# Ternary feed-forward: the rounding's second operation moved from VectorE to ScalarE, ahead of the next silu

### What does this kernel compute?

```python
def _act_quant(x):
    scale = 127.0 / jnp.clip(jnp.max(jnp.abs(x), axis=-1, keepdims=True), 1e-05)
    xq = jnp.clip(jnp.round(x * scale), -128.0, 127.0) / scale
    return x + jax.lax.stop_gradient(xq - x)

def _bitlinear(x, w):
    return jnp.einsum('bsi,oi->bso', _act_quant(x), _weight_quant(w))

gate = jax.nn.silu(_bitlinear(x, w_gate))      # 128 -> 512
up = _bitlinear(x, w_up)                       # 128 -> 512
return _bitlinear(gate * up, w_down)           # 512 -> 128
```

### What does the change do?

VectorE's first rounding operation stays and now raises a semaphore of its own, `h_rounded`. The subtraction becomes an identity of ScalarE whose bias is a column that holds -12582912, set once at the start by GpSimd. In ScalarE's order it stands behind `unit_low` and ahead of the silu of batch b+1; for the last batch it stands ahead of the next attention's first copies.

```diff
+        minus_round = sb("minus_round", [P, 1])
...
+        h_rounded = sem("h_rounded")
...
+            pool.memset(minus_round[:, :], -ROUND)
...
             def bitffn(ph):
+                def whole(b, p):
+
+                    act.wait_ge(h_rounded, b + 1)
+                    act.activation(hq[:, p, :], gate[:, p, :], ACT.Identity, bias=minus_round[:, :]).then_inc(s["h"], 1)
+
                 def step(b, p, has):
                     def rest():
 
                         if 1 <= b <= UNITS:
                             unit_low(b - 1)
+                        if has(0):
+                            whole(b, p)
 
                     if has(1):
                         bit_front(ph, b + 1, 1 - p, rest)
                     else:
                         if has(0):
+                            whole(b, p)
                             copy_input("attn1", 0, 0, S_BANK[0][:, 0:P])
...
-                        m = rounded(gate[:, p, :], h0[:, p, :], p, 1)
-                        need(m)
-                        dve.tensor_scalar(hq[:, p, :], gate[:, p, :], ROUND, None, ALU.subtract).then_inc(s["h"], 1)
+                        dve.tensor_scalar(gate[:, p, :], h0[:, p, :], qscale[:, p, 1:2], ROUND, ALU.mult, ALU.add)\
+                           .then_inc(h_rounded, 1)
```

### What did one profiled run look like?

The page is one execution under the profiler, slowest core; times in us unless marked ns, Lnnn a source line. Parts: engine busy times, 40 slices in busy tenths (PEclk is TensorE's granted clock), DMA queues, the critical chain, the costliest instruction groups (busy, mean ns, idle before and its releaser), DMA issues. The chain is left out here.

```text
span 751.5 us, 16018 instructions
## 1 busy us (share of the span) xinstructions
PE 597.1 (79%) x5147; PEld 488.6 (65%) x5150; DVE 578.8 (77%) x2623; ACT 507.4 (68%) x1104; POOL 297.5 (40%) x383
## 2 busy tenths in 40 slices
PE   6589868799898777777777653545987999999998
PEld 5466523566697666666666532334985668999998
DVE  8989899788627999999999999767458884333332
ACT  7478745689546787887878732210868887877785
POOL 7744101544035676777767674220015530000000
PEclk9789989899999999999999955555999999999999
DMA  4232375732300000000000110000060000000000
GB/s 141 33 47 15 59 230 98 213 60 40 57 1 2 1 1 2 1 2 2 1 1 2 44 59 12 0 0 1 2 225 1 1 3 1 5 5 8 6 5 8
DMA packets 37154, 26.20 MB, mean 35 GB/s; under 512 B 11286, under 2 KB 30798, under 8 KB 37071
## 3 DMA queue, kind: packets, MB, share of 16 engines
q1 hardware_dynamic: 37071, 25.18, 14.1%
HBM read 19.92 MB, written 3.67 MB: 31 GB/s over the span
## 5 line engine op out<-in xcount | busy, mean ns | idle before, releaser
L2217 DVE MATCH_REPLACE8 sb_shared<-sb_v,sb_shared 128x128 f32<-128x128 f32 x512 | 135.1, 273 | 0.0
L582 POOL TENSOR_TENSOR sb_rstd<-sb_ve,sb_minus_half 128x1 f32<-128x1 f32 x48 | 27.2, 567 | 217.0 <-DVE sb_ve L1912 204.1
L2211 DVE MAX8 sb_v<-sb_shared 128x8 f32<-128x128 f32 x512 | 110.0, 276 | 0.2 <-ACT sb_shared L1662 0.2
L1137 PE MATMUL bank<-sb_w,sb_hT 128*128 128x128 f32 x512 | 71.3, 283 | 34.9 <-ACT sb_id_rep L1671 33.4
L1137 PEld LDWEIGHTS bank<-sb_w,sb_hT 128*128 128x128 f32 x512 | 64.3, 196 | 39.4 <-ACT sb_hT L1640 38.9
L1768 ACT ACTIVATE sb_k_part<-bank,sb_b_col 128x128 f32<-128x128 f32 x256 | 70.5, 388 | 25.2 <-PE bank L937 25.1
L2331 DVE SCALAR_TENSOR_TENSOR sb_x_res<-bank,sb_gates,sb_x_res 128x128 f32<-128x128 f32 x64 | 22.4, 351 | 68.8 <-PE bank L1298 68.6
L1575 ACT COPY sb_pt_sb<-bank 128x512 f32<-128x512 f32 x96 | 57.1, 595 | 25.2 <-PE bank L975 24.3
L2083 DVE TENSOR_TENSOR sb_p_sb<-bank,sb_mx 128x512 f32<-128x512 f32 x96 | 66.8, 696 | 5.8 <-DVE sb_mx L2075 0.5
L904 PE MATMUL bank<-sb_ctx_tok,sb_w 128*128 128x128 f32 x512 | 69.6, 280 | 0.0
L2075 DVE TENSOR_REDUCE sb_mx<-bank 128x4 f32<-128x512 f32 x96 | 65.4, 681 | 5.4 <-PE bank L870 5.1
(11 more groups left out here) (337 smaller groups left out, 1393.1 us busy)
## 6 DMA issues: line engine op xcount, KB each, us to landing
sb_w<-in_L_ffn_w SPq DMA_DIRECT2D x16, 256.0 KB, 5.5
sb_k_st<-key_parts SPq DMA_DIRECT2D x64, 64.0 KB
sb_w<-in_L_ffn_W SPq DMA_DIRECT2D x16, 256.0 KB, 4.5
key_parts<-sb_k_part SPq DMA_DIRECT2D x6, 512.0 KB, 7.4
sb_k_part<-key_parts SPq DMA_DIRECT2D x4, 512.0 KB, 8.2
sb_k_st<-sb_k_part SPq DMA_DIRECT2D x48, 32.0 KB
sb_w<-in_L_ffn_W_down SPq DMA_DIRECT2D x2, 456.0 KB
sb_w<-in_L_ffn_W_up SPq DMA_DIRECT2D x1, 682.0 KB
```

The source lines that it names most:

```text
L1137: ins = pe.matmul(Y_BANK[1][:, 0:D], hT[:, e % 2, c, :], w2[:, e, c, :], start=(c == 0), stop=(c == NC - 1))
L2211: found[j] = own.mark(dve.max(v8[:, r, j, rnd, :], src[:, r, j, :]))
L2217: ins = dve.match_replace(sel[:, r, j, :], v8[:, r, j, rnd, :], src[:, r, j, :], TAKEN)
```

### How long did it take before?

| | |
|---|---|
| time, median of 3 runs | 754.17 us (752.36 to 755.68) |
| profiled execution | 753.33 us, span 751.5 us |
| mean granted TensorE clock | 0.916 of full speed |
| busy over the span | PE 597.1 us, DVE 578.8 us, ACT 507.4 us, POOL 297.5 us |
| busy from 94 to 136 us (42 us, the feed-forward) | PE 30.43 us, DVE 38.80 us, ACT 19.89 us, POOL 4.74 us |

### What was predicted before the run?

The prediction had the lengthened TensorE and ScalarE ring, 5.5 us, pace the feed-forward instead of VectorE. +3.0 us for five turns and +1.8 us at the end made +4.8 us: 759.0 us, range 754.5 to 763.0.

### Faster or slower?

New time over old: 1.0088, so slower.

The kernel after the change takes 761.39 us (median of 4 runs, 759.38 to 762.39) beside 754.21 us for the kernel before: a ratio of 1.0088, with a 95% interval of 1.0073 to 1.0104. It is 7.2 us slower. The profiled execution took 759.38 us, with a span of 757.6 us.

The account below looks back on a forecast made before the run.

Parts of the forecast that it names:

- VectorE's relief: Ternary feed-forward: the subtraction, 0.427 us, leaves VectorE in each of eight steps; 3.4 us if VectorE alone set the pace.
- a ring of TensorE and ScalarE: Feed-forward steps: ScalarE's key unit, TensorE's transposes, the keys' matmuls and correction, forecast to turn in 4.67 us before the change.
- The ring's new length: Feed-forward steps: transposes start 1.34 us after the key unit's start instead of 0.48, so 4.67 + 0.86 = 5.5 us per turn.
- the old pace: Feed-forward before the change: VectorE, almost never idle, starts a gating product every 4.9 us on average.
- The step that missed: Feed-forward steps: the 5.5 us ring, longer than VectorE's old step, paces the stage, 0.6 us more per turn.
- The term: Five turns between the six key units at 0.6 us each: +3.0 us.
- The end: End of the feed-forward: last identity delays the next attention's first input copy from 132.86 to about 134.7 us, passed on: +1.8 us.

### Why the prediction came out as it did

**The main cause.** In ScalarE's order the identity stands behind the operation that ends a unit of the keys (the low unit), and TensorE's transposes of the rounded values wait for it; behind the transposes, in TensorE's order, stands the keys' product, and behind that product come ScalarE's high unit, TensorE's correction and the next low unit. This closes a ring of 5.46 us per step, where the steps had taken 4.67 to 5.01 us. The five turns between the six units took 27.31 us instead of 23.94: 3.4 us. That the dependence does it was shown by moving the identity alone: ahead of the low unit the turn fell to 5.05 us on average (759.45 us in all), behind the silu it rose to 6.04 us (762.60 us); and an identity of equal size added to the kernel before in the same place, for which nothing waits, cost 0.6 us in all (754.84 us). The second loss, 2.6 us, lies at the end of the stage.

**VectorE's relief was worth nothing, as forecast.** The prediction held that VectorE was nearly always busy and yet that a ring of TensorE and ScalarE ran close beside it. The eight subtractions were 3.4 us of VectorE's time; its busy time fell by 4.5 us, and it sat idle 6.8 us ahead of six gating products, waiting for the silu. With the silu put ahead of the identity it waited longer (0.99 us per step instead of 0.82), so the silu's place was not the reason. The Trainium skill (Perfetto Trace Analysis, Optimizing Scalar/DVE Operations) says that with a saturated VectorE moving some work to ScalarE may make sense. VectorE was busy 38.8 of 42 us here, and the move still cost 7.2 us.

**The ring's new length was right, the old pace that it was compared with was mis-sized.** Forecast were 5.5 us per turn, measured 5.46. The identity was estimated at 0.65 us and took 0.71. The Trainium skill (ScalarE: Activation LUTs, What ACT_TABLE_LOAD costs) gives 280 ns + 0.833 ns per element for an activation whose bias is a column, 707 ns at 512 elements; the trace agrees, with 710. The step that missed is the one that compared 5.5 us with VectorE's average step of 4.9 us and so took 0.6 us per turn, 3.0 us in all. The units had come faster than that: 4.66, 4.67, 4.67, 4.93 and 5.01 us apart, 4.79 on average, because TensorE and ScalarE caught up with VectorE after a late first unit: the first unit began 8.65 us after the first gating product, the sixth 7.61 us after the sixth. The term measured 3.4 us.

**The end was right as far as the copy, and too small behind it.** Forecast were 1.8 us for the next attention's first input copy, behind the last identity; measured were 1.9 us (5.08 instead of 3.20 us after the last unit). Left out was what followed: TensorE sat idle 2.45 us ahead of the first query projection instead of 0.45, its granted clock fell from 1.0 to 0.5 of 2.4 GHz, that is 1.2 GHz, just as the projection began, and the first two projections took 1.85 and 2.05 us instead of 1.13 each. In the kernel before the clock fell too, but 5.1 us after the copy, when both were done. The way from the copy to the last output sum grew by 0.7 us, and the end cost 2.6 us. With VectorE's subtraction put back for the last batch alone, the pause was 0.45 us, the projections took 1.13 us each, and the end was as short as before the change (9.57 us against 9.72). The eight traces agree: the four with an identity ahead of that copy had a pause of 2.1 to 2.5 us and projections of 1.85 to 2.05 us, the four without it a pause of 0.45 us and 1.13 us. No run changed the pause without moving that identity.

**The sum.** The forecast of 759.0 us stood on +3.0 and +1.8 us. The traces show +3.4 and +2.6, 6.0 us in all; measured were +7.2 us, and +5.5 us when the same kernel ran again. With the identity ahead of the low unit and the last batch on VectorE the kernel took 755.91 us beside 754.71 before, so what neither loss explains is at most 0.3% by the 95% interval. The profiled executions, 753.33 and 759.38 us, differ by 6.05 us. The remaining microsecond up or down is put down to the scatter of single executions, two parts of which were seen. Behind the last output sum the same changed kernel took 611.3 us in one trace and 613.8 in the other; over the eight traces it was 610.6 to 613.8 us, and the three longest (613.3 and more) are those in which the granted clock fell once more, between 552 and 562 us. And ahead of the first unit TensorE's clock came back at different times. Windows of the kernel before, then of the kernel after:

```profile
103.00:105.00 2.00, 1.75 (x7) 0.86 (x6) 1.90 (x9) 0.74 (x2) 0.55 (x1) 0.80 0.61 196
105.00:107.00 2.00, 1.88 (x10) 0.80 (x8) 1.86 (x9) 1.28 (x3) 0.00 (x0) 1.00 0.00 0
```

```profile
103.00:105.00 2.00, 1.76 (x8) 0.97 (x6) 1.67 (x7) 0.84 (x2) 0.37 (x1) 0.50 0.00 0
105.00:107.00 2.00, 2.00 (x6) 0.57 (x4) 1.27 (x8) 0.29 (x1) 0.00 (x0) 0.85 0.00 0
```

The first low unit began 8.65 us after the first gating product before the change and 9.74 us after it, but also 9.65 us in the kernel before with the added identity that nothing waits for, and 9.03 us when the changed kernel ran again. This microsecond is therefore not put down to the change.

**What stays open.** Putting back the last batch's subtraction alone gave 756.33 us, 5.1 us less than the changed kernel at first and 3.9 us less than its second median, while the traces show 2.7 us at the end. The profiled executions of the two differ by only 1.7 us (759.38 and 757.66), so their traces cannot show where the rest lies.

### What carries over to other kernels?

Before an operation goes from a busy engine to a freer one, follow the freer engine's order: what waits for the result, what stands behind that waiter in its engine's order, and whether this leads back to the instruction ahead of the new place. If it does, the operation lengthens each turn of the ring although the engine has time to spare: here an operation of 0.71 us made turns of 4.67 to 5.01 us into 5.46, with ScalarE busy for 20 of 42 us before. Of the three places tried, the gap in which the engine waits anyway was the best (ahead of the low key unit, 5.05 us per turn on average). Look apart from that at the last turn, where the operation may stand ahead of the next stage's first instruction.

### What was not expected of the hardware?

A delay of 1.9 us became one of 2.6 us along with an earlier fall of TensorE's granted clock: after an idle time of 2.45 us instead of 0.45 the first query projection ran mostly at 1.2 GHz, 1.85 us instead of 1.13. The clock fell in the kernel before as well, only later, behind the projections. And a kernel with the same instructions got its full clock back at different times: in two traces of the changed kernel the granted clock from 105 to 107 us was 0.85 and 1.00, and the first low unit came 9.74 and 9.03 us after the first gating product.
